# First attention: scores of two heads as neighbouring 32-row products, with unmasked queries

### What does this kernel compute?

```python
def _ln(t, w, b):
    m = jnp.mean(t, axis=-1, keepdims=True)
    v = jnp.var(t, axis=-1, keepdims=True)
    return (t - m) * jax.lax.rsqrt(v + EPS) * w + b
def _attn(q, k, v):
    s = jnp.einsum('bhqd,bhkd->bhqk', q, k) * SCALE
    p = jax.nn.softmax(s, axis=-1)
    return jnp.einsum('bhqk,bhkd->bhqd', p, v)
# H = 16 heads, HD = 32, DCA = 16
k_dca = _ln(kv_dca[:, :, 0], kn_dca_w, kn_dca_b)
q = _ln((x @ Wq + bq).reshape(b, s1, H, HD), qn_w, qn_b)
k = _ln(kv[..., :HD], kn_w, kn_b)
ctx = _attn(qT, k.transpose(0, 2, 1, 3), v.transpose(0, 2, 1, 3))
ctx_dca = _attn(qT, k_dca.transpose(0, 2, 1, 3), v_dca.transpose(0, 2, 1, 3))
ctx = ctx + DCA_WEIGHT * ctx_dca
return ctx @ Wo + bo
```

### What was edited?

Queries are kept once, in the layout of the keys (one chunk of 128 partitions holds four heads), written straight by ScalarE (sample 1) or VectorE (sample 0). The masked copies, the mask and GpSimd's part in the queries are gone. The scores of one head are a product over that head's 32 rows alone, and two heads are issued one behind the other at every even step; the pair waits for the exponentials of the later of the two banks it overwrites.

```diff
@@ -163,8 +163,6 @@
         bk, bv, bq, bd, bo = (bias[:, a * D:b * D] for a, b in ((0, 1), (1, 2), (2, 3), (3, 5), (5, 6)))
         columns = sb("columns", [P, 6])
         qw, qb, kw, kb, dw, db = (columns[:, i:i + 1] for i in range(6))
-        head_rows = sb("head_rows", [P, G])
-        q_all = sb("q_all", [P, 2, S])
         dcaT = sb("dcaT", [P, CT, DR])
         kdT, vd = sb("kdT", [P, NG, DR]), sb("vd", [DR, D])
         xn, xnT = sb("xn", [S, D]), sb("xnT", [P, DT, S])
...
@@ -172,7 +170,7 @@
         nmean, msq, rstd = sb("nmean", [P, KT + 2, H]), sb("msq", [P, KT + 2, H]), sb("rstd", [P, KT + 2, H])
         kn, qn = sb("kn", [KR, KT, D]), sb("qn", [S, D])
         raw_d, sq_d, kn_d = raw[0:DR, :], sq[0:DR, 0, :], raw[0:DR, :]
-        keysT, qT = sb("keysT", [P, NG, KV]), sb("qT", [P, H, S])
+        keysT, qT = sb("keysT", [P, NG, KV]), sb("qT", [P, NG, S])
         vals = sb("vals", [KR, B, KT, D])
         probs, probsT = sb("probs", [S, 4, KV]), sb("probsT", [KR, 2, KT, G, S])
         nmax, sums, rsum = sb("nmax", [S, 4, 2]), sb("sums", [S, 4, 2]), sb("rsum", [S, 4, 2])
...
@@ -261,12 +259,6 @@
 
         @block.gpsimd
         def _(pool):
-            pool.memset(head_rows[:, :], 0.0).then_inc(set_up, 1)
-
-            for j in range(G):
-                pool.wait_ge(set_up, 1 + j)
-                pool.memset(head_rows[HD0 * j:HD0 * j + HD0, j:j + 1], 1.0).then_inc(set_up, 1)
-            pool.wait_ge(set_up, 1 + G)
             outs = [kn[:, 0, :], kn[:, 1, :], kn[:, 2, :], qn[:, :], kn_d[:, :]]
 
             def normalise(k, b):
...
@@ -280,17 +272,9 @@
                 pool.tensor_tensor(by_head(outs[k]), by_head(centred_rows(k)), rstd[0:rows, k, :].unsqueeze(2).broadcast_to([rows, H, HD0]),
                                    ALU.mult).then_inc(normed, 1)
 
-            def queries(c, b):
-
-                pool.wait_ge(q_affine, b * NG + c + 1)
-                pool.tensor_tensor(qT[:, G * c:G * c + G, :], q_all[:, c % 2, :].unsqueeze(1).broadcast_to([P, G, S]),
-                                   head_rows[:, :].unsqueeze(2).broadcast_to([P, G, S]), ALU.mult).then_inc(q_ready, 1)
-
             tnorm.root_of(pool, 0)
             for k in range(LAST_ROWS + 1):
                 normalise(k, 0)
-            for c in range(NG):
-                queries(c, 0)
             pool.wait_ge(w_o, 32)
 
             for b in range(B):
...
@@ -302,9 +286,6 @@
                         normalise((3, 5, 6, 7).index(h), b + 1)
                     if h == 8:
                         pool.tensor_tensor(x_all[:, b, :], x_all[:, b, :], bo[0:S, :], ALU.add).then_inc(x_biased, 1)
-                    if ahead and h >= 12:
-                        queries(h - 12, b + 1)
-
 
             for n, ((rows, hi, lo), arrived, g) in enumerate(((pre.wk, pre.wk_in, 0), (pre.wq, pre.wq_in, 0), (pre.wk, pre.wk_in, 1))):
                 pool.wait_ge(arrived[g], 16)
...
@@ -342,8 +323,7 @@
                     ins.then_inc(keys_ready, 1)
                     return
                 act.activation(keysT[:, c, NM:KV], kdT[:, c, b * ND:(b + 1) * ND], ACT.Copy).then_inc(keys_ready, 1)
-                act.wait_ge(q_ready, b * NG + c - 1)
-                act.activation(q_all[:, c % 2, :], chunk_bank(c, b)[:, KV:KV + S], ACT.Identity, bias=qb, scale=qw).then_inc(q_affine, 1)
+                act.activation(qT[:, c, :], chunk_bank(c, b)[:, KV:KV + S], ACT.Identity, bias=qb, scale=qw).then_inc(q_ready, 1)
 
             def exp(h, n):
 
...
@@ -465,9 +445,7 @@
             def first_queries(c):
 
                 dve.wait_ge(keys_ready, c + 1)
-                if c >= 2:
-                    dve.wait_ge(q_ready, c - 1)
-                dve.tensor_scalar(q_all[:, c % 2, :], chunk_bank(c, 0)[:, KV:KV + S], qw, qb, ALU.mult, ALU.add).then_inc(q_affine, 1)
+                dve.tensor_scalar(qT[:, c, :], chunk_bank(c, 0)[:, KV:KV + S], qw, qb, ALU.mult, ALU.add).then_inc(q_ready, 1)
 
             def last_keys():
 
...
@@ -624,24 +602,25 @@
                 if c == 0:
                     pe.wait_ge(normed, nth(KT, b))
                 if b or c >= 2:
-                    pe.wait_ge(q_affine, b * NG + c - (0 if b else 1))
+                    pe.wait_ge(q_ready, b * NG + c - (0 if b else 1))
                 bank_ = chunk_bank(c, b)
                 for t in range(KT):
                     pe.transpose(bank_[:, t * KR:(t + 1) * KR], kn[:, t, c * P:(c + 1) * P], ident[0:KR, 0:KR])
                 pe.transpose(bank_[:, KV:KV + S], qn[:, c * P:(c + 1) * P], ident[0:S, 0:S]).then_inc(trs, 1)
 
-            def score(h, n, b):
+            def score_pair(h, n, b):
                 if n == 2:
-                    pe.wait_ge(q_affine, NG)
-                    pe.wait_ge(d_kdt, 1)
+                    pe.wait_ge(q_ready, NG)
                 if n == TO_PROJ:
                     pe.wait_ge(unit_v, EB * B)
                 if n >= 4:
-                    pe.wait_ge(exps, n - 3)
+                    pe.wait_ge(exps, n - 2)
                 if h % G == 0:
                     pe.wait_ge(keys_ready, NG + 1 + (b - 1) * NG + h // G + 1 if b else NG + 1)
                     pe.wait_ge(q_ready, b * NG + h // G + 1)
-                pe.matmul(scores_bank(n)[0:S, 0:KV], qT[:, h, :], keysT[:, h // G, :], start=True, stop=True).then_inc(scores, 1)
+                for j in range(2):
+                    its = slice(HD0 * ((h + j) % G), HD0 * ((h + j) % G) + HD0)
+                    pe.matmul(scores_bank(n + j)[0:S, 0:KV], qT[its, h // G, :], keysT[its, h // G, :], start=True, stop=True).then_inc(scores, 1)
 
             def pt(h, n, b):
 
...
@@ -704,19 +683,18 @@
             values(1, 0)
 
             pe.wait_ge(normed, LAST_ROWS + 1)
-            pe.wait_ge(q_affine, NG - 1)
+            pe.wait_ge(q_ready, NG - 1)
             for g in range(NG):
                 ins = pe.transpose(tbank[:, g * DR:(g + 1) * DR], kn_d[:, g * P:(g + 1) * P], ident[0:DR, 0:DR])
             ins.then_inc(d_knt, 1)
             pe.wait_ge(d_raw, 2)
-            for n in range(2):
-                score(n, n, 0)
+            score_pair(0, 0, 0)
 
             for b in range(B):
                 for h in range(H):
                     n = b * H + h
-                    if n + 2 < B * H:
-                        score((h + 2) % H, n + 2, (n + 2) // H)
+                    if h % 2 == 0 and n + 2 < B * H:
+                        score_pair((h + 2) % H, n + 2, (n + 2) // H)
                     if n >= 1:
                         pt((h - 1) % H, n - 1, b if h else b - 1)
                     if b:
```

More of the change, by code:

```diff
@@ L188, in phase_attention0 @@
             "first_in", "w_k", "w_q", "w_d", "w_v", "w_o"))
-        vd_patch, set_up, params_late = sem("vd_patch"), sem("set_up"), sem("params_late")
+        vd_patch, params_late = sem("vd_patch"), sem("params_late")
         wk_centred, inverted, kq_hi, kq_split = sem("wk_centred"), sem("inverted"), sem("kq_hi"), sem("kq_split")
@@ L193, in phase_attention0 @@
         centred, squared, msqs, rooted, normed = (sem(n) for n in ("centred", "squared", "msqs", "rooted", "normed"))
-        keys_ready, q_affine, q_ready = sem("keys_ready"), sem("q_affine"), sem("q_ready")
+        keys_ready, q_ready = sem("keys_ready"), sem("q_ready")
         maxes, exps, rsums, pnorms = sem("maxes"), sem("exps"), sem("rsums"), sem("pnorms")
```

### Where does the old version spend its time?

The page is one execution under the profiler, slowest core; times in us unless marked ns, Lnnn a source line. Parts: engine busy times, 40 slices in busy tenths (PEclk is TensorE's granted clock), DMA queues, the critical chain, the costliest instruction groups (busy, mean ns, idle before and its releaser), DMA issues. The chain is left out here.

```text
span 410.8 us, 6170 instructions; the slowest of 8 cores (400.0 to 410.8 us)
## 1 busy us (share of the span) xinstructions
PE 357.6 (87%) x2095; PEld 274.7 (67%) x2095; DVE 271.6 (66%) x634; ACT 202.0 (49%) x695; POOL 122.7 (30%) x149
## 2 busy tenths in 40 slices
PE   6899839886987999889999999999887878699996
PEld 5324424452455766778788878888776667699974
DVE  1677915979975785876866587667546169598610
ACT  1126611792573683966756676565434162286400
POOL 1034470559203463432222323223022066200000
PEclk9699968996999999999999999999998999699999
DMA  6989940000000001900531030103079162000001
GB/s 166 307 236 269 187 79 0 2 2 0 1 2 1 2 1 34 253 22 0 145 113 52 2 103 2 51 2 102 4 203 319 79 187 89 0 2 2 1 3 43
DMA packets 17171, 31.48 MB, mean 77 GB/s; under 512 B 4722, under 2 KB 5234, under 8 KB 17140
## 3 DMA queue, kind: packets, MB, share of 16 engines
q1 hardware_dynamic: 16372, 30.13, 26.2%
q10 hardware_dynamic: 768, 0.95, 1.0%
HBM read 30.56 MB, written 0.46 MB: 76 GB/s over the span
## 5 line engine op out<-in xcount | busy, mean ns | idle before, releaser
L932 POOL TENSOR_TENSOR a_msq<-a_msq,a_eps 125x4 f32<-125x4 f32 (+1 forms) x32 | 13.1, 411 | 95.1 <-ACT a_squares L959 95.0
L959 ACT ACTIVATE a_squares<-a_proj 125x128 bf16<-125x128 f32 (+1 forms) x112 | 29.7, 292 | 10.5 <-PE a_proj L1294 10.4
L934 POOL TENSOR_TENSOR a_root<-a_msq,neg_half 125x4 f32<-125x4 f32 (+1 forms) x32 | 33.8, 1057 | 2.5
L652 PEld LDWEIGHTS a_pt<-ident,a_probs 112*125 112x125 f32 x96 | 14.3, 194 | 24.8 <-DVE a_probs L563 21.5
L1135 DVE TENSOR_TENSOR a_probsT_lo<-a_pt,a_probsT_hi 125x336 fp32r<-125x336 f32 x31 | 15.5, 500 | 22.5 <-ACT a_probsT_hi L990 22.5
L990 ACT ACTIVATE a_probsT_hi<-a_pt 125x336 fp32r<-125x336 f32 x31 | 14.5, 469 | 28.9 <-PE a_m L1294 23.5
L652 PE MATMUL a_pt<-ident,a_probs 112*125 112x112 f32 x96 | 17.6, 294 | 9.6 <-DVE a_probs L563 6.7
L1104 DVE TENSOR_TENSOR a_kn<-a_proj,a_root 125x512 f32<-125x512 f32 (+1 forms) x28 | 19.3, 689 | 8.8 <-POOL a_root L934 8.7
L959 ACT ACTIVATION_READ_ACCUMULATOR a_squares<-a_proj 125x1 f32 (+1 forms) x112 | 24.8, 224 | 0.0
L562 DVE TENSOR_SCALAR a_probs<-a_probs,a_rsum 112x359 f32<-112x359 f32 x32 | 21.7, 677 | 1.1
L981 ACT ACTIVATE a_probs<-a_s,a_nmax 112x375 f32<-112x375 f32 x32 | 19.1, 596 | 4.0 <-DVE a_nmax L1123 4.0
(11 more groups left out here) (398 smaller groups left out, 1162.4 us busy)
## 6 DMA issues: line engine op xcount, KB each, us to landing
pre_wq_loaded<-in_L_xattn_Wq SPq DMA_DIRECT2D x4, 1024.0 KB, 11.9
a_wo_loaded<-in_L_xattn_Wo SPq DMA_DIRECT2D x4, 1024.0 KB, 9.1
pre_late_w_gate_loaded<-in_L_ffn_W_gate SPq DMA_DIRECT2D x1, 2752.0 KB, 16.0
pre_late_w_up_loaded<-in_L_ffn_W_up SPq DMA_DIRECT2D x1, 2752.0 KB, 22.9
f_w_down_loaded<-in_L_ffn_W_down SPq DMA_DIRECT2D x1, 2560.0 KB, 10.9
pre_wk_loaded<-in_L_xattn_Wk SPq DMA_DIRECT2D x4, 512.0 KB, 8.9
a_wv<-in_L_xattn_Wv SPq DMA_DIRECT2D x4, 512.0 KB, 5.2
a_wq<-in_L_xattn_Wq SPq DMA_DIRECT2D x1, 1024.0 KB, 13.5
```

The source lines that it names most:

```text
L652: ins = pe.transpose(ptbank[0:KR, t * S:(t + 1) * S], probs[:, h % 4, t * KR:(t + 1) * KR], ident[0:S, 0:S])
L934: pool.tensor_tensor(root[0:rows, m % 4, :], msq[0:rows, m % 4, :], neg_half[0:rows, :].broadcast_to([rows, G]), ALU.pow).then_inc(roots, 1)
L959: ins = act.activation(squares[0:rows, m % 4, cols], unit_bank(m)[0:rows, cols], ACT.Square, scale=SCALE, accum_out=msq[0:rows, m % 4, j:j ...
```

### How fast was the old version?

| what | value |
|---|---|
| time, median of 3 runs | 412.37 us (411.6 to 413.19) |
| span of the profiled execution, slowest core | 410.8 us (cores 400.0 to 410.8) |
| PE busy in the span | 357.6 us (87%) |
| DVE busy | 271.6 us (66%) |
| ACT busy | 202.0 us (49%) |
| POOL busy | 122.7 us (30%) |
| scores of the first attention, PE L644 | 64 passes between 37.4 and 118.5 us |
| masked queries, POOL L286 | 8 instructions, median 927 ns |

### What was expected?

It took a transfer to bound the kernel up to 59 us, then TensorE, with ScalarE and VectorE close behind. 412.4 - 3.7 (pairs) - 0.5 (masked copies) + 1.5 (splits) = 409.7 us; predicted 409.5, range 405.5 to 413.8.

### What happened to the run time?

The kernel now needs 2.2% more time.

The changed kernel took 421.43 us (419.59 to 423.16, 4 runs) against 412.25 us of the kernel before: 1.0219 times as long, 95% interval 1.0175 to 1.0263. It is slower by 9.2 us; whether by more than 2% the interval leaves open. (In some runs of the experiments cores of one die or of both were disturbed: those runs are left out of every ratio, and rows of such a run are shown only for cores that it did not reach.)

What follows compares the result with a forecast made beforehand.

Steps and rivals of the forecast that it cites:

- the sum itself: Whole kernel: 412.4 us less 3.7 for pairs, less 0.5 for masked copies, plus 1.5 for earlier splits, giving 409.7 us.
- the time that pairs save on TensorE: Scores behind 59 us: fully overlapping heads save 0.63 us a pair, 7.5 us of TensorE over 12 pairs.
- a saving of 3.7 us: Attention behind 59 us: half of the 7.5 us that pairs save on TensorE, counted as gain.
- The overlap of a pair: Paired scores on TensorE: products on different parts of the array overlap; full overlap saves 0.63 us a pair.
- half of the saving would be lost to the other engines: Behind 59 us: ScalarE and VectorE have only 18 to 24% of slack, so 3.7 of 7.5 us is counted.
- The earlier weight splits, charged with 1.5 us: End of sample 0: GpSimd's splits start some 12 us earlier and stall VectorE's normalisation, costing 1.5 us.
- The half microsecond for the masked copies: Before the first head of sample 1: dropping the masked copies removes a wait of about 0.5 us.
- The strongest way to the other side: Pairs and splits: no overlap and earlier splits costing 3 us in full give 415 us; chance of slower 0.16.
- The gain before the first values product: Up to 59 us: nothing gained, as TensorE already waits 6.83 us there for a transfer.

### Why was the prediction wrong?

- **The main cause: with scores of 32 rows TensorE stayed at its half clock for 30 us of sample 0.** With 32-row scores alone put into the kernel before (one line, the masked copies still made) the kernel took 422.1 to 426.6 us, 1.031 times as long; with the change, but scores of 128 rows one at a time, it took 412.2 us (one run) against 412.6. In the first of these TensorE was busy 16.00 of 16 us and ran at 0.50, its 1.2 GHz. On every traced core of that kernel, and of the changed one, the longest stretch at 0.50 was 30 us or more, in the kernel before 2.5 to 6.5 us. What the clock is worth shows on a core that kept 1.00 (in a trial of the changed kernel with 36 extra products of 128 x 128 beside the splits): from its first product with the values to its end, sample 0 took 45.9 us there, 53.2 to 55.0 us on the cores of the changed kernel and 44.1 to 47.1 us on those of the kernel before.
- **It is not a law that 32-row scores run at half clock.** Once the output projection had brought the clock back, steps of the same kind ran at 1.00 with TensorE busy 16.00 of 16 us. Nor did they always keep a lost clock low: with the weight splits put back to their old place, it returned among paired scores on five of eight cores, and was then lost for nearly all of sample 1. What decides between the two is open, and so is whether the clock follows the fewer rows at work or the longer time that such a product holds TensorE: the two were not tried apart.
- **The step that failed** was the sum itself: it counted the time that pairs save on TensorE, 7.5 us and half of it in the end, with durations of the kernel before, taken at a clock of 1.00, and let that clock stand. In the changed kernel it was 0.50 from 84 to 112 us, and 21.0 us of TensorE's busy time lie there. In place of a saving of 3.7 us, 7.7 us were lost up to the end of sample 0, and 2.1 us more in sample 1. What should have been forecast is that other products can mean another clock. The rows shown then did not say so; the kernel before kept 1.00 from 78 to 92 us with TensorE busy 12.1 of 14 us, so its busy share was no guide.
- **The overlap of a pair was right.** Two 32-row scores take 0.82 us from start to the next transposes at full clock, where two full ones took about 1.4 (0.63 and 0.79). The pairs are worth 2 to 6 us: the changed kernel took 421.4 us and with the same products one at a time 426.1 and 427.5; with the weight splits put back to their old place it took 421.0 in pairs and 423.4 one at a time. They win back part of what their rows lose.
- **The forecast that half of the saving would be lost to the other engines** was too mild even at full clock. Sample 1, at 1.00 on the core shown, took 23.2 us, before 21.1: a loss where a gain was counted. Four heads took 6.58 us late in sample 1 (118.54 to 125.12), before 6.12 (111.73 to 117.85). With both scores ahead of the two transposes, the second transpose waits for the copy of the first: 5.1 us in eight waits, before 1.7 us in three. This is read from the trace; the order within a pair was not tried apart.
- **A 32-row score alone holds TensorE 0.81 us until the transposes, a full one 0.63 or 0.79.** Four heads took 6.85 us with it at full clock (115.20 to 122.05 in the one-line trial), before 6.12. The Trainium skill, page "TensorEngine Tiling (Array Packing)", section "Key Properties", says that changing the tiling mode drains the engine. The trace agrees with that in sign, by up to 0.18 us a score.
- **The earlier weight splits, charged with 1.5 us, were not what made the kernel slow, but their cost is not settled.** They did start early and did hold VectorE (4.48 us beside a split of 4.49). Putting them back left 421.0 us. With that, the three cores that lost the clock as the changed kernel does took 51.5 to 51.7 us for sample 0 instead of 53.2 to 55.0, 1.5 to 3.5 us less, so the charge was of the right size or low; the slowest core won nothing, as five others lost the clock in sample 1 instead. With scores of 128 rows the early splits gave 412.2 us. With 32-row scores one at a time their place mattered too: 426.1 and 427.5 us early, 423.4 put back.
- **The half microsecond for the masked copies was right**: TensorE's wait of 0.5 us for them is gone.
- **The strongest way to the other side that the prediction gave**, no overlap and 3 us for the splits, named neither the clock nor the wait between two transposes. It gave 415 us: the direction came out, but by other causes. The overlap that it denied was there, and the splits alone, even at 3 us, do not make up 9.2 us.
- **The gain before the first values product was rightly left out**: that product still waits for its transfer, at 59.8 us (58.9 before). Why it is 0.9 us later on the core shown is open. TensorE stood 4.7 us before it (6.8 before), so the heads ahead of it had not become faster.
- The Trainium skill, page "TensorE: Matmul & The Clock Gate", Part 1, says that the engine is throttled by default and that sustained matmul activity releases it. The trace does not agree for every kind of product: 16.00 us busy of 16 with 32-row scores among the steps stayed at 0.50, where steps of the same kind later, at the same busy time, stayed at 1.00.

### What carries over to other kernels?

A product that fills the array with zeros may be paying for the clock of all the work around it. Before cutting rows, look at what else TensorE does in that stage, and read the granted clock by stretch of a one-line trial, beside the busy time. Full products put among the short ones may hold the clock, but 36 of them did so here on few cores, and the kernel still took 420.1 to 422.2 us; how many would do it was not found. A pair placed so that something still stands between two transposes that share a bank should save their wait; that was not tried either.

### What did the runs show of the hardware?

- TensorE can be recorded as busy for 20.00 of 20 us and still be at 1.2 GHz. In the kernel before with 32-row scores, what brought it back was a block of eight products of 128 rows by 512 columns (109.7 to 114.4 us); behind it, steps of the same kind stayed at 1.00 (114 to 130 us). With pairs and late splits the clock came back on five of eight cores without such a block, among paired scores (1.00 from 86 to 91 us on the core shown).
- After a stop of TensorE beside the splits, the clock was at 0.50 in the stretch from 84 to 92 us and at 1.00 from 94 us on with 128-row scores; with 32-row scores in the same order of work (one at a time, early splits) it was 0.50 from 88 to 114 us, with TensorE busy 25.89 of 26 us.
- Two products on different row groups overlap almost fully at either clock: 0.82 us for a pair at full clock and 1.52 us at half, against 0.81 and 1.51 us for a single 32-row score.
